# Summing all eight probability tiles of a pair on VectorE before the ones products

## The diff under test

In pairs 8 to 28 VectorE adds the first half's sum to the third `p_sum` tile at the end of the pair (`sum_six`), and this to the fourth (`sum_all`), where it used to add the third and the fourth. The ones products then read one tile: the four column groups of `side_ps` hold two heads and two halves of the 512 queries, 256 columns each. `den` is copied 256 columns wide, its four rows are turned into 32 partitions each, and the addition of two halves ahead of the reciprocal is left out in these pairs.

```diff
--- before.py
+++ after.py
@@ -41,6 +41,7 @@
 WO_LAG = 3
 LATE_X = 11
 THREE_PARTS = (0, 1, NPAIR - 2)
+EIGHTS = range(PAIRS, NPAIR - 3)
 DUO = 2 * P
 DUOS = PAIRS // 2
 FILLS = 4
@@ -167,16 +168,23 @@
     for h in range(2):
         for e in range(2):
             at = DH * h + QUAD * e
-            row = sh.den[at:at + 1, :].rearrange("a (p j) -> a p j", p=DH)
-            sp.dma_start(sh.den_rows[DH * h:DH * h + DH, e, :], row).then_inc(sh.den_turned, DMA)
+            if n in EIGHTS:
+                row = sh.den[at:at + 1, 0:NQ // 2].rearrange("a (p j) -> a p j", p=QUAD)
+                sp.dma_start(sh.den_rows[at:at + QUAD, 0, :], row).then_inc(sh.den_turned, DMA)
+            else:
+                row = sh.den[at:at + 1, :].rearrange("a (p j) -> a p j", p=DH)
+                sp.dma_start(sh.den_rows[DH * h:DH * h + DH, e, :], row).then_inc(sh.den_turned, DMA)
 
 
 def invert_den(dve, sh, n):
 
     wait(dve, sh.den_turned, 4 * DMA * (n + 1))
     wait(dve, sh.inv_stored, DMA * n)
+    if n in EIGHTS:
+        dve.reciprocal(sh.inv_rows[:], sh.den_rows[:, 0, :]).then_inc(sh.den_inv, 1)
+        return
     dve.tensor_tensor(sh.inv_rows[:], sh.den_rows[:, 0, :], sh.den_rows[:, 1, :], ALU.add).then_inc(sh.den_added, 1)
-    wait(dve, sh.den_added, n + 1)
+    wait(dve, sh.den_added, n + 1 - sum(1 for i in EIGHTS if i < n))
     dve.reciprocal(sh.inv_rows[:], sh.inv_rows[:]).then_inc(sh.den_inv, 1)
 
 
@@ -486,7 +494,7 @@
 
         def quads(n):
 
-            return sum(1 if i in THREE_PARTS else 2 for i in range(min(n, NPAIR - 2) + 1))
+            return sum(1 if i in THREE_PARTS else 3 if i in EIGHTS else 2 for i in range(min(n, NPAIR - 2) + 1))
 
         def k_half(t, half):
 
@@ -889,7 +897,13 @@
                 pe.wait_ge(ones_ready, 1)
                 wait(pe, den_evac, n)
                 wait(pe, y_added, 2 * (n - 1))
-                if n == NPAIR - 1:
+                if n in EIGHTS:
+                    for e in range(2):
+                        for h in range(2):
+                            at, half = DH * h + QUAD * e, slice(e * (NQ // 2), (e + 1) * (NQ // 2))
+                            mm = pe.matmul(side_ps[at:at + QUAD, 0:NQ // 2], ones[:], p_sum[3][:, h, half],
+                                           start=True, stop=True)
+                elif n == NPAIR - 1:
                     mm = ones_round([(0, p_sum[2]), (1, p_sum[3])], False, True)
                 elif n in THREE_PARTS:
                     ones_round([(0, p_sum[1])], True, False)
@@ -1107,7 +1121,8 @@
                 act.wait_ge(den_ready, n + 1)
 
                 wait(act, o_scaled, n)
-                act.copy(den[:], side_ps[:]).then_inc(den_evac, 1)
+                width = NQ // 2 if n in EIGHTS else NQ
+                act.copy(den[:, 0:width], side_ps[:, 0:width]).then_inc(den_evac, 1)
 
             def round_weights(w):
 
@@ -1415,6 +1430,17 @@
                 first, second = p_sum[2 * half], p_sum[2 * half + 1]
                 dve.tensor_tensor(second[:], first[:], second[:], ALU.add).then_inc(quads_up, 1)
 
+            def sum_six(n):
+
+                dve.wait_ge(quads_up, quads(n) - 2)
+                dve.wait_ge(summed_up, MACROS * n + 4)
+                dve.tensor_tensor(p_sum[2][:], p_sum[1][:], p_sum[2][:], ALU.add).then_inc(quads_up, 1)
+
+            def sum_all(n):
+
+                dve.wait_ge(quads_up, quads(n) - 1)
+                dve.tensor_tensor(p_sum[3][:], p_sum[2][:], p_sum[3][:], ALU.add).then_inc(quads_up, 1)
+
             dve.wait_ge(power_ready, 3)
             stats_first(0)
             stats_first(1)
@@ -1501,7 +1527,10 @@
                     if m == 0 and n >= 3:
                         add_y(dve, sh, n - 3, 1, side_ps, bo)
                     if m == 0 and n > 0 and n - 1 not in THREE_PARTS:
-                        sum_quad(n - 1, 1)
+                        if n - 1 in EIGHTS:
+                            sum_all(n - 1)
+                        else:
+                            sum_quad(n - 1, 1)
                     if m == 2 and n >= 2:
                         add_y(dve, sh, n - 2, 0, side_ps, bo)
                     sum_up(n, m)
@@ -1533,6 +1562,8 @@
                             split_weights(n + 2)
                         if n == 29:
                             invert_gate(dve, sh, 0, 1)
+                    if m == 3 and n in EIGHTS:
+                        sum_six(n)
                     if m == 3:
                         if t < TILES:
                             split_tile(t)
```

## The computation

```python
attn = jnp.einsum('bhnd,bhsd->bhns', q, k) * scale
attn = jnp.clip(attn, -11.0, 11.0)
attn = jax.nn.softmax(attn, axis=-1)
out = jnp.einsum('bhns,bhsd->bhnd', attn, v)
out = out.transpose(0, 2, 1, 3).reshape(b, n, INNER)
return out @ Wo + bo
```

## Where the time went without the edit

| | |
|---|---|
| median of 3 runs | 1012.51 us (1011.68 to 1013.43) |
| profiled execution: time, span | 1013.12 us, 1011.3 us |
| TensorE (PE) busy | 978.9 us, 97% |
| VectorE (DVE) busy | 809.5 us, 80% |
| ScalarE (ACT) busy | 531.8 us, 53% |
| GpSimd (POOL) busy | 146.1 us, 14% |
| mean granted TensorE clock | 0.996 |

### Its profile

One profiled execution on the slowest core, in us unless ns is written; L12 is line 12 of the kernel. 1 busy time (PEld: TensorE's weight loads), 2 busy tenths in 40 slices (PEclk: granted clock), 3 DMA queues, 4 the chain that ended last, 5 costly groups with the idle time before them and its releaser, 6 DMA issues. The chain is left out here.

```text
span 1011.3 us, 16015 instructions
## 1 busy us (share of the span) xinstructions
PE 978.9 (97%) x5712; PEld 620.5 (61%) x5712; DVE 809.5 (80%) x1277; ACT 531.8 (53%) x765; POOL 146.1 (14%) x130
## 2 busy tenths in 40 slices
PE   4999999999999999999999999999999899999998
PEld 3744555555555555555555555555555368889898
DVE  7788999999999989898988887998889876545332
ACT  3666666566665666565656555555555532222221
POOL 3200000000000000000000000320000144444443
PEclk8999999999999999999999999999999999999999
DMA  7343323333232323333333223232222471342331
GB/s 217 111 132 95 111 85 110 103 102 88 77 90 74 89 74 97 89 99 79 97 83 90 64 85 84 84 84 84 85 63 65 131 266 54 126 126 84 115 113 44
DMA packets 68569, 99.84 MB, mean 99 GB/s; under 512 B 21840, under 2 KB 44624, under 8 KB 66448
## 3 DMA queue, kind: packets, MB, share of 16 engines
q1 hardware_dynamic: 68496, 98.89, 32.5%
HBM read 70.01 MB, written 10.75 MB: 80 GB/s over the span
## 5 line engine op out<-in xcount | busy, mean ns | idle before, releaser
L1099 ACT ACTIVATE wide_a<-score_ps 128x1024 f32<-128x1024 f32 x256 | 248.8, 1026 | 118.2 <-PE score_ps L859 118.0
L1401 DVE TENSOR_SCALAR wide_a<-wide_a 128x1024 f32<-128x1024 f32 x256 | 170.3, 691 | 48.1 <-ACT wide_a L1099 47.8
L1410 DVE TENSOR_TENSOR p_sum<-wide_a 128x1024 f32<-128x1024 f32 x128 | 158.5, 1238 | 2.4
L872 PE MATMUL o_ps<-wide_a,v_sb 128*64 128x512 f32 x512 | 124.0, 605 | 0.7 <-issue 0.6
L872 PE MATMUL o_ps<-wide_a,values_a 128*64 128x512 f32 x512 | 124.0, 605 | 0.2 <-issue 0.2
L859 PE MATMUL score_ps<-q_hi,k_hi 64*128 64x512 f32 x512 | 115.0, 445 | 3.3 <-ACT wide_a L1099 1.8
L859 PEld LDWEIGHTS score_ps<-q_hi,k_hi 64*128 64x128 f32 x512 | 47.9, 183 | 114.0 <-issue 79.5
L1917 DVE SCALAR_TENSOR_TENSOR act<-h_ps,wide_a 128x512 f32<-128x512 f32 x64 | 44.1, 690 | 89.2 <-PE h_ps L150 83.8
L1843 ACT CAST act_hi<-act 128x512 fp32r<-128x512 f32 x64 | 39.8, 622 | 138.1 <-DVE act L1917 138.1
L859 PE MATMUL score_ps<-q_hi,k_lo 64*128 64x512 f32 x512 | 101.1, 391 | 0.0
L859 PE MATMUL score_ps<-q_lo,k_hi 64*128 64x512 f32 x512 | 100.4, 388 | 0.0
(11 more groups left out here) (218 smaller groups left out, 1924.6 us busy)
## 6 DMA issues: line engine op xcount, KB each, us to landing
wide_a<-sel_dram SPq DMA_DIRECT2D x16, 1024.0 KB, 4.8
k_swap<-k SPq DMA_DIRECT2D x124, 128.0 KB, 2.3
w_hi<-packs_hi SPq DMA_DIRECT2D x26, 384.0 KB, 3.1
w_lo<-packs_lo SPq DMA_DIRECT2D x26, 384.0 KB, 3.7
den<-inv_dram SPq DMA_DIRECT2D x64, 128.0 KB, 2.9
ctx_raw<-ctx SPq DMA_DIRECT2D x24, 128.0 KB, 2.3
packs_hi<-w_hi SPq DMA_DIRECT2D x8, 384.0 KB, 2.9
packs_lo<-w_lo SPq DMA_DIRECT2D x8, 384.0 KB, 3.4
```

The costliest lines, as they stand in the source:

```text
L872: mm = pe.matmul(o_ps[DH * h:DH * h + DH, :], v_sb[n // 2 % 2][:, at:at + DH], probs[s % RING][:, h, :], start=(s == 0), stop=(s == STEPS ...
L1099: act.activation(probs[s % RING][:], score_ps[s % 2][:], ACT.Exp, scale=DH ** -0.5).then_inc(exp_done, 1)
L1401: dve.tensor_scalar(probs[s % RING][:], probs[s % RING][:], CLIP_HI, CLIP_LO, ALU.min, ALU.max).then_inc(clipped, 1)
L1410: dve.tensor_tensor(p_sum[m][:], first, second, ALU.add).then_inc(summed_up, 1)
```

## Timing with the edit

The edit cost 0.89% of the run time.

With the change the kernel takes 1021.72 us, median of 4 runs (1021.03 to 1022.99), against 1012.58 before: a ratio of 1.0089 (95% interval 1.0074 to 1.0104), 9.1 us slower. The profiled execution took 1022.99 us with a span of 1021.2; VectorE is busy for 827.8 us (809.5 before), TensorE for 974.0 (978.9).

The account below looks back on a forecast made before the run. TensorE was taken to set the pace from the eighth pair on, VectorE close behind. Adding 3 us in fourteen pairs and taking off 3 us in the last seven gave about no change: 1013 us, range 1005 to 1020.

Parts of the forecast that it names:

- the fourteen pairs: Pairs up to 21, where the loop was to outgrow the pair: 3 us slower booked.
- TensorE's saving: Ones round of eight instructions at half the columns: 0.43 us less TensorE time per pair, 9 us over 21 pairs.
- The loop: o_lo, ScalarE and VectorE waiting on each other: 23.6 us before, 24.4 after, 0.2 over the pair's 24.2.
- slack of 1.04 us: Time between the end of ScalarE's o_raw copy and TensorE's next attend, which the added addition was to eat.
- The late pairs: Last seven pairs, VectorE less busy: 0.43 us a pair comes through, 3 us faster, less perhaps 0.5 for other waits.
- The way to slower: Strongest slower case: loop 0.6 us over in fourteen pairs and the gain of the last seven lost, about 1021 us.
- the late gain: The 3 us that TensorE was to save in the last seven pairs.

## Looking back

### Why the prediction was wrong

The prediction said 1013 us, about no change, from three terms: TensorE saves 0.43 us in each of 21 pairs; in the fourteen pairs up to 21 a loop over VectorE and ScalarE grows past the pair and costs 3 us; in the last seven pairs TensorE's saving comes through, for 3 us. It took 1021.72 us against 1012.58. Two steps failed: the fourteen pairs cost 6.1 us instead of 3, and the rest of the attention lost about 3 us where a gain was booked.

The main cause is the added VectorE addition, by its place in the order. Alone, with everything else as before, it made the kernel 16.3 us slower (1029.2 us against 1012.92); the narrower products alone made it 7.8 us faster (1005.16). The addition delays o_lo, VectorE's subtraction that reads `o_raw`, for which ScalarE's copy of the next `o_ps` into `o_raw`, its exponential behind that and TensorE's next products wait. From pair 24 on it also delays VectorE's reading of the head tiles (the first rows of the feed-forward layer's input), whose bank TensorE's k products (the keys of the next pair) need. Each place was tried by order alone, at the same work: o_lo moved ahead gave 1017.07 us, the addition behind the head tiles 1018.8. No run joined the two.

**What bounds the kernel.** The prediction had TensorE set the pace, with VectorE about 2.2 us short of full in a pair of 24.2. That holds for the kernel before. With the addition it no longer holds in pairs 8 to 20: when the ones products alone were made 512 columns wide again the pace stayed at 24.58 us a pair (24.56 with the change), and TensorE's idle time fell from 10.2 to 5.2 us instead.

**TensorE's saving.** Right in size: 0.42 us, from 1.06 to 0.64 a round, and 24.17 to 23.75 us a pair with the narrow products alone.

**The loop.** Right in mechanism: o_lo later, o_raw's copy later (a wait of 3.23 us for 2.13), exp and the next clip later, TensorE idle. With o_lo about 2 us earlier, ahead of one addition and the statistics of a tile, TensorE's idle time ahead of the `o_ps` products went from 10.2 us to none, and nine pairs went from 24.68 to 23.90 us each. The loop's length was put at 24.4 us, and pairs with no other wait took 24.34 to 24.43. That figure is in part luck: it starts from 23.6 us for the loop before, put without working, while the slack of 1.04 us that the prediction read in a pair of 24.2 gives 23.2 before and 24.0 after, which is under the pair.

The failed size is the cost of the fourteen pairs: 3 us were booked, and the stretch from pair 7 to 21 took 6.1 more (338.07, then 344.14). The loop's own excess is 2.9 of it, as booked: pairs 8 to 19 took 24.43 us each when their DMA waits are taken off, for 24.20 as they stood before. The prediction had the loop as a fixed length and left the DMA out of it. In six of these pairs VectorE's scaling of o_raw waited for the DMAs that spread the inverse sums, 2.9 us together (1.3 before). This row of VectorE in pair 15 is one of them:

```profile
450.09 0.69 DVE L209 TENSOR_TENSOR o_raw<-o_raw,den 128x512 f32<-128x512 f32 x1 [0.72 <-DMA den<-inv_dram]
```

That pair took 25.10 us, which is 24.4 and the 0.72 of the wait; the others are 24.5 and their wait (0.86 of waiting: 25.36; 0.44: 24.94; 0.38: 24.88). The kernel with wide ones products and the addition shows the same (0.86: 25.36; 0.50: 25.00). Without the addition such waits cost almost nothing. With the narrow products alone this row stands in a pair of 24.18 us, another pair with 0.55 us of waiting took 24.08, and pairs of that length without any took 24.08 as well; only part of a wait of 1.09 us showed (24.68):

```profile
466.38 0.69 DVE L209 TENSOR_TENSOR o_raw<-o_raw,den 128x512 f32<-128x512 f32 x1 [0.59 <-DMA den<-inv_dram]
```

So once the loop has no slack, a wait in it is paid in full. Another 1.0 us is the step into pair 8, the first with the addition (24.91 us after 23.90), and 0.7 came back in pair 20 (23.15 after 23.83).

**The late pairs.** This step failed in sign. The prediction took VectorE's idle time there, 41.29 us busy of the 50 from 600 to 650, as room for the addition. Pairs 21 and 22 did gain, 0.3 and 0.4 us. From pair 23 on the kernel lost 3.8 us instead. The stretch that was read ends just as the head tiles begin; in the next 50 us of the kernel before, VectorE is busy for 44.98 us and TensorE for 47.65 only (busy us of TensorE, its weight loads, VectorE, ScalarE and GpSimd, then clock, DMA share and GB/s):

```profile
650.00:700.00 50.00, 47.65 (x276) 27.50 (x276) 44.98 (x59) 27.46 (x36) 12.11 (x6) 1.00 0.30 85
```

VectorE reads the head tiles there that TensorE waits for directly, and the addition stands ahead of them: TensorE's waits for them went from 3.8 to 7.5 us. With the addition put behind these tiles in four pairs the waits fell to 4.0 us and the stretch to 172.9 us, as before the change; with the whole change left out of pairs 23 to 28 it took 173.8. The waits alone do not make up the 3.8, though they are of the same size. The saving still comes in six of these pairs, 2.5 us, and TensorE's granted clock fell to 0.5 twice, for 3.41 us each, which the kernel before does not have. By the starts of matmuls at either clock (0.43 us apart for 0.23), a fall costs an estimated 1.6 us: 3.7 of waits and 3.2 of clock less 2.5 is 4.4. The clock term is not the addition's alone, as one such fall also came with the narrow products alone. An average busy share does not show what the next engine waits for.

**The way to slower.** The prediction named 1021 us for the case that the loop is 0.6 us over and the late gain is lost. That this number came is luck: the loop was 0.24 over, DMA waits and the step into pair 8 made up the rest of the 6.1, and the late pairs lost time where that case has them even.

**The tests' own misses.** For the addition alone 1023 to 1027 us were expected, and 1029.2 came: it also has the full copy of `den` and the small addition again, both inside the loop, 0.41 us a pair by the rows. For o_lo moved ahead 1009 to 1015 us were expected, and 1017.07 came: TensorE's wait moved on to the last sum itself (3.6 us ahead of the ones products), one pair waited 2.42 us for a DMA, and the late stretch was not helped at all (179.5 us, 176.7 with the change).

### What to carry to other kernels

Work moved from the busiest engine to one with idle time is free only if everything behind it in that engine's order that another engine waits for has slack enough. So go through the receiving engine's order: which of its results ends a wait elsewhere, and how much slack does that result have? The Trainium skill, "Perfetto Trace Analysis", section "Identifying the Most-Contended Engine", advises to optimize the most-contended engine first, by occupancy for VectorE, ScalarE and GpSimd, while TensorE is judged by its arithmetic rate and by the share of time in weight loads. In the kernel before, weight loads were busy for 61% of the span and VectorE for 80%, so by these two shares VectorE was the fuller. The runs show both as tight: relieving TensorE gave 7.8 us by itself, and the work put on VectorE for it cost 16.3. And where an order leaves an engine no slack, small DMA waits that used to vanish are paid in full.

### What the runs showed of the hardware

TensorE's granted clock fell to 0.5, 1.2 of its 2.4 GHz, in the middle of the kernel within or just behind idle stretches, some as short as 1.75 to 2.6 us. With the change it fell at 651.8 us, after 1.79 us of idle time that ended at 650.9, and at 706.4 us, after 3.58 us that ended at 705.3; each time for 3.41 us, in which matmuls of 512 columns started 0.43 us apart instead of 0.23. In the kernel with o_lo moved ahead it fell at 502.6 us, 2.2 us into an idle stretch of 2.63, and at 669.9 us, behind one of 1.75. An idle stretch of much the same length need not do it: 1.78 us at 642.0 us in that same kernel had no fall behind it. Neither had 2.17 us at 694.5 us in the kernel before, while 2.17 us with the narrow products alone and 2.18 us with the addition behind the head tiles had one. The Trainium skill, "TensorE: Matmul & The Clock Gate", section "What's actually happening", says that the throttled state is the default and that activity releases it; the traces agree, with the clock at 0.5 only in the first 62 us, at the very end and within or behind such idle stretches.

On VectorE an addition of 128x1024 that stands behind another one without waiting for it starts 1.13 us after it, although each is shown with 1.22. The added addition started 1.33 us behind the instruction ahead of it (403.65 and 404.98 us), so it cost about 0.2 us more than a row of the same shape elsewhere suggests. It waits for that instruction to end, yet does not read what it wrote: `sum_six` waits for `summed_up` at `MACROS * n + 4`, which is the sum into the fourth `p_sum` tile, and reads the second and third. In a loop that is 0.24 us over, 0.2 us is most of the excess; a kernel with the wait one lower was not run.
